# Second expert layer: results gated and summed in sorted tiles in SBUF, then scattered by adding transfers into an output that already holds X

## The edit

In the second layer alone, VectorE no longer copies the results out for SyncE to store. It multiplies each of the three results of a turn by its gate (zero for the rows of the tile that belong to another expert) and adds it into the sorted tile in SBUF. The gates in sorted order are made on TensorE by 32 further small matmuls, from the gate split into three bf16 parts. X is stored to the output before the layer, and GpSimd scatters the 32 sorted tiles with adding transfers (`compute_op=ALU.add`) to the tokens' rows there, tile k as soon as the turns that can touch it are done. The store to `routed_out`, the gather back, and the final multiply and store go. Some semaphores are shared by the two layers.

```diff
@@ SyncE
             experts(1)
-            keep_normed(ffn[1])
-            routed_tiles(ffn[1])
             for g in range(NG):
                 a, b = g * GT, (g + 1) * GT
-                sp.wait_ge(ffn[1].added, g + 1)
+                sp.wait_ge(d_x, g + 1)
                 sp.dma_start(out_tiles[:, a:b, :], X[:, a:b, :]).then_inc(s_out, 16)
-            sp.wait_ge(s_out, 16 * NG)
+            keep_normed(ffn[1])
+            sp.wait_ge(s_added, 16 * NT)
@@ GpSimd, routed(f), after the 32 gathers by source
+                if f.n == 2:
+                    pool.wait_ge(s_out, 16 * NG)
+                    for k in range(NT):
+                        pool.wait_ge(f.y, min(k + E - 1, RT - 1) // 3 + 2)
+                        pool.indirect_dma_start(out=out_rows,
+                                                out_offset=bass.IndirectOffsetOnAxis(ap=source[:, k:k + 1], axis=0),
+                                                in_=sorted_y[:, k, :], in_offset=None,
+                                                compute_op=ALU.add).then_inc(s_added, 16)
+                    return
                 pool.wait_ge(f.stored, 16 * (RT // 3 + 1))
@@ GpSimd, before routed(ffn[1])
+            pool.iota(first_slot, [[P, RT]], base=-P * (E - 1), channel_multiplier=1,
+                      allow_small_or_imprecise_dtypes=True).then_inc(s_tables, 1)
+            pool.wait_ge(d_turn.xs, NG)
+            pool.memset(sorted_y, 0.0).then_inc(s_tables, 1)
@@ VectorE, route_ffn
                 dve.wait_ge(f.routed, 2)
-                dve.wait_ge(f.source_ps, 1)
+                if n == 1:
+                    ch.link(V.tensor_copy(gate_part[:, 0], gate[:, :]))
+                    ch.link(V.tensor_tensor(gate_rest, gate[:, :], gate_part[:, 0], ALU.subtract))
+                    ch.link(V.tensor_copy(gate_part[:, 1], gate_rest))
+                    ch.link(V.tensor_tensor(gate_part[:, 2], gate_rest, gate_part[:, 1], ALU.subtract))
+                    for c in range(3):
+                        last = V.tensor_tensor(gate_hot[:, c], hot_tile, each(gate_part[:, c]), ALU.mult)
+                    last.then_inc(f.to_turn, 1)
+                dve.wait_ge(f.source_ps, f.n)
                 ch.link(V.tensor_scalar(ktab[:, 0:NT], bank[2][:, NT:2 * NT], float(P), None, ALU.mult))
                 V.tensor_tensor(source[:, :], ktab[:, 0:NT], bank[2][:, 0:NT], ALU.add).then_inc(f.source, 1)
+                if n == 1:
+                    reached_now = kcmp[:, :, :]
...
+                    ch.link(V.tensor_tensor(inside, inside, highest, ALU.mult))
+                    dve.wait_ge(f.gate_ps, 1)
+                    ch.link(V.tensor_copy(gate_slot, bank[1][:, 0:NT]))
+                    for c in range(1, 3):
+                        ch.link(V.tensor_tensor(gate_slot, gate_slot, bank[1][:, c * NT:(c + 1) * NT], ALU.add))
@@ VectorE, tiles(i): one turn
                     if turned is not None:
                         turned_tiles(i + 1, turned=turned)
+                    if n == 1:
+                        three = dve.value_load(etab[0:1, bass.ds(i, 1)], min_val=0, max_val=E ** 3 - 1)
+                        behind = [three % E, three // E % E, three // (E * E)]
+                        for s in range(3):
+                            last = V.tensor_tensor(gate_pair[:, s:s + 1], inside_at(i * 3 + s),
+                                                   gate_at(i * 3 + s + behind[s]), ALU.mult)
+                            ch.step(last)
+                        ch.wait()
+                        apart(dve, f.y_ps, i + 1)
+                        for s in range(3):
+                            row = y_at(i * 3 + s + behind[s])
+                            last = V.scalar_tensor_tensor(out=row, in0=bank[7][:, s * P:(s + 1) * P],
+                                                          scalar=gate_pair[:, s:s + 1], in1=row, op0=ALU.mult,
+                                                          op1=ALU.add)
+                            ch.link(last)
+                        dve.sem_inc(f.y, 1)
+                        return
                     dve.wait_ge(f.stored, i * 16 + 16)
                     dve.wait_ge(f.y_ps, i + 1)
                     V.tensor_copy(ry, bank[7][:, 0:3 * P].rearrange("p (s d) -> p s d", s=3)).then_inc(f.y, 1)
@@ VectorE, at the end
             route_ffn(ffn[1], 1)
-            for g in range(NG):
-                gathered_group(ffn[1], g)
-                dve.sem_inc(ffn[1].added, 1)
@@ TensorE, route_ffn, behind the 32 matmuls that make source
+                if n == 1:
+                    pe_.wait_ge(f.to_turn, 3)
+                    for j in range(NT):
+                        q, r = j // R8, j % R8
+                        last = mm(bank[1][:, 0:3 * NT], hot_place[:, q, :, r], gate_hot[:, :, q, :, r],
+                                  start=(j == 0), stop=(j == NT - 1))
+                    last.then_inc(f.gate_ps, 1)
```

More of the change, by code:

```diff
@@ L109, in hybrid_kernel @@
         Y = r_zs[:, 1, :].rearrange("p (j d) -> p j d", j=NT)
+        gate_hot = r_zs[:, 1, 0:3 * NT * NT // 2].bitcast(BF16).rearrange("p (c q k r) -> p c q k r", c=3,
+                                                                          q=NT // R8, r=R8)
+        padded_y = r_delta[:, :, :].rearrange("p b t -> p (b t)")[:, 0:(RT + E - 1) * P].rearrange(
+            "p (k d) -> p k d", d=D)
+        sorted_y = padded_y[:, E - 1:E - 1 + NT, :]
         XA = r_delta[:, 0, :].rearrange("p (j d) -> p j d", j=NT)
@@ L117, in hybrid_kernel @@
         ktab = early[:, 1856:1856 + RT]
+        bound = early[:, 2496:2496 + RT * (E - 1)].rearrange("p (k e) -> p k e", e=E - 1)
+        lowest, highest, slot_no, inside = (early[:, 2784 + k * RT:2784 + (k + 1) * RT] for k in range(4))
+        gate_part = early[:, 2944:2944 + 3 * NT // 2].bitcast(BF16).rearrange("p (c j) -> p c j", c=3)
+        gate_rest = early[:, 2992:2992 + NT]
+        gate_slot = early[:, 3024:3024 + NT]
+        padded_gate = early[:, 3024 - (E - 1):3024 + RT]
+        gate_pair = early[:, 3072:3072 + 3]
+        first_slot = early[:, 3080:3080 + RT]
         bff2_s = early[0:3, 2048:2048 + D]
@@ L300, in __init__ @@
                 self.xT = sem(f"{tag}_xT")
+        gathered = [sem(f"f_gathered{g}") for g in range(NG)]
+        shifted, exps, kept = sem("f_shifted"), sem("f_exps"), sem("f_kept")
+        hot_tile_made, source_ps, source_made = sem("f_hot_tile"), sem("f_source_ps"), sem("f_source")
         class Ffn:
             def __init__(self, l):
+                self.n = l + 1
                 self.turn = Turn(f"f{l}")
@@ L306, in __init__ @@
                 self.logits_s = sem(f"f{l}_logits_s")
-                self.shifted = sem(f"f{l}_shifted")
-                self.exps = sem(f"f{l}_exps")
+                self.shifted = shifted
+                self.exps = exps
                 self.to_turn = sem(f"f{l}_to_turn")
@@ L313, in __init__ @@
                 self.routed = sem(f"f{l}_routed")
-                self.kept = sem(f"f{l}_kept")
-                self.hot_tile = sem(f"f{l}_hot_tile")
+                self.kept = kept
+                self.hot_tile = hot_tile_made
                 self.tile_ids = sem(f"f{l}_tile_ids")
                 self.hot_place = sem(f"f{l}_hot_place")
-                self.source_ps = sem(f"f{l}_source_ps")
-                self.source = sem(f"f{l}_source")
+                self.source_ps = source_ps
+                self.source = source_made
                 self.loaded = [sem(f"f{l}_loaded{u}") for u in range(2)]
@@ L325, in __init__ @@
                 self.y_ps = sem(f"f{l}_y_ps")
+                self.gate_ps = sem(f"f{l}_gate_ps")
                 self.y = sem(f"f{l}_y")
                 self.stored = sem(f"f{l}_stored")
-                self.gathered = [sem(f"f{l}_gathered{g}") for g in range(NG)]
-                self.added = sem(f"f{l}_added")
         ffn = [Ffn(0), Ffn(1)]
@@ L376, in hybrid_kernel @@
         s_out = sem("s_out")
+        s_added = sem("s_added")
         x_tiles = x_in.rearrange("b (h p) d -> p (b h) d", p=P)
         out_tiles = out.rearrange("b (h p) d -> p (b h) d", p=P)
+        out_rows = out.rearrange("b s d -> (b s) d")
         def col(v, axis=1):
@@ L582, in routed @@
             def routed(f):
-                pool.wait_ge(f.source, 1)
-                pool.wait_ge(f.kept, 16)
+                pool.wait_ge(f.source, f.n)
+                pool.wait_ge(f.kept, 16 * f.n)
                 for i in range(TURNS):
@@ L598, in routed @@
                                                                                 axis=0)).then_inc(
-                                                f.gathered[j // GT], 16)
+                                                gathered[j // GT], 16)
             routed(ffn[0])
@@ L688, in route_ffn @@
             def route_ffn(f):
-                act.wait_ge(f.shifted, 1)
+                act.wait_ge(f.shifted, f.n)
                 A(pe, pe, ACT.Exp).then_inc(f.exps, 1)
```

(39 more changed lines are left out.)

## The computation

```python
def _L0_ffn_ref(x, Wg, W1, W2):
    ...
    xt = x.reshape(T, D)
    logits = xt @ Wg
    probs = jax.nn.softmax(logits, axis=-1)
    pT = probs.T
    _, top_idx = jax.lax.top_k(pT, cap)
    ...
    tok2exp = jnp.where(assigned, jnp.argmax(masked, axis=0), jnp.argmax(pT, axis=0))
    weights = jnp.take_along_axis(probs, tok2exp[:, None], axis=1)[:, 0]
    out = jnp.zeros_like(xt)
    for e in range(E):
        gate = jnp.where(tok2exp == e, weights, 0.0)
        h = jax.nn.gelu(xt @ W1[e], approximate=False) @ W2[e]
        out = out + gate[:, None] * h
    return out.reshape(B, S, D)
...
x = x + attention(layernorm(x))
x = x + _L0_ffn_ref(layernorm(x), Wg, W1, W2)
x = x + mamba_and_dense_block(x)
x = x + _L0_ffn_ref(layernorm(x), Wg, W1, W2)
```

## Where the time went without the edit

| | before |
|---|---|
| median of 3 runs | 896.06 us (894.95 to 896.78) |
| profiled execution, its own time | 896.11 us |
| its span in the trace | 894.0 us |
| busy: TensorE / VectorE / ScalarE / GpSimd | 650.4 / 687.1 / 556.4 / 444.5 us |
| software DMA queue (the indirect transfers) | 4096 packets, 8.40 MB, 3.8% of 16 engines' span |
| hardware DMA queue | 57866 packets, 53.30 MB, 20.3% |

### One profiled run, no edit

The page is one execution under the profiler, slowest core; times in us unless marked ns, Lnnn a source line. Parts: engine busy times, 40 slices in busy tenths (PEclk is TensorE's granted clock), DMA queues, the critical chain, the costliest instruction groups (busy, mean ns, idle before and its releaser), DMA issues.

```text
span 894.0 us, 14483 instructions
## 1 busy us (share of the span) xinstructions
PE 650.4 (73%) x4509; PEld 529.7 (59%) x4510; DVE 687.1 (77%) x1736; ACT 556.4 (62%) x1183; POOL 444.5 (50%) x301
## 2 busy tenths in 40 slices
PE   3897116875989688989899999989899971168600
PEld 2687005862433377878788888878777760058600
DVE  7785884547987699999999999999987758845322
ACT  1565502333789999999999999999455635023200
POOL 4000005717400299899999989898510000057174
PEclk9999555996999799999999999999999995559955
DMA  8100301322100133333333333334400003013233
GB/s 230 14 0 1 95 0 44 104 69 53 36 2 8 38 102 109 98 107 102 103 105 103 104 101 107 100 109 124 131 1 2 1 1 94 0 42 105 69 100 83
DMA packets 62024, 62.48 MB, mean 70 GB/s; under 512 B 9415, under 2 KB 43018, under 8 KB 61962
## 3 DMA queue, kind: packets, MB, share of 16 engines
q1 hardware_dynamic: 57866, 53.30, 20.3%
q0 software_dynamic: 4096, 8.40, 3.8%
HBM read 50.01 MB, written 11.67 MB: 69 GB/s over the span
## 4 chain that ended last, share of the span: by engine, by line
ACT 36%; PE 31%; DVE 16%; POOL 6%; issue 6%; DMA 3%; DVEq 0%; POOLq 0%; SPq 0%; ACTq 0%
ACT work L823 16%; ACT dBuT L806 8%; ACT wfold L806 7%; PE bank L1563 5%; POOL r_zs L596 5%; DVE work L1036 4%; PE decay_ps L1572 4%; PE bank L1794 3%; PE bank L1782 1%; PE decay_ps L1782 1%; POOL work L617 1%; PE decay_ps L1739 1%; PE bank L1621 1%; PE decay_ps L1655 1%; PE bank L1611 1%
## 5 line engine op out<-in xcount | busy, mean ns | idle before, releaser
L1321 DVE TENSOR_TENSOR_SCAN work<-work,decay_ps 128x1024 f32<-128x1024 f32 x128 | 291.3, 2276 | 7.0 <-issue 3.1
L617 POOL TENSOR_TENSOR work<-work,C_bc 128x1024 f32<-128x1024 f32 x86 | 204.3, 2378 | 14.4 <-DVE work L1321 10.2
L591 POOL DMA_INDIRECT work<-normed_rows,source x64 | 61.1, 955 | 264.2 <-DVE source L1153 245.3
L823 ACT ACTIVATE work<-r_delta,Aneg 128x510 f32<-128x510 f32 x256 | 170.0, 716 | 1.6 <-DVE work L1304 1.0
L1709 PE MATMUL bank<-ident,work 128*128 128x128 f32 x1024 | 132.8, 273 | 0.1
L1709 PEld LDWEIGHTS bank<-ident,work 128*128 128x128 f32 x1024 | 116.1, 141 | 0.3 <-POOL work L617 0.3
L617 POOL TENSOR_TENSOR work<-work,win_s 128x1024 f32<-128x1024 f32 x42 | 99.9, 2378 | 6.9 <-DVE work L1321 4.9
L596 POOL DMA_INDIRECT r_zs<-routed_out,pos x64 | 60.7, 949 | 52.9 <-DMA routed_out<-work 34.0
L806 ACT ACTIVATE wfold<-duT,B_T 128x256 f32<-128x256 f32 x192 | 83.2, 502 | 0.1
L806 ACT ACTIVATE dBuT<-duT,B_T 128x256 f32<-128x256 f32 x192 | 83.2, 502 | 0.0
L701 ACT ACTIVATE work<-bank 128x256 f32<-128x256 f32 x78 | 30.0, 384 | 83.5 <-PE bank L1563 80.5
(11 more groups left out here) (292 smaller groups left out, 1400.1 us busy)
## 6 DMA issues: line engine op xcount, KB each, us to landing
C_bc<-routed_out SPq DMA_DIRECT2D x86, 256.0 KB, 3.2
win_s<-routed_out SPq DMA_DIRECT2D x42, 256.0 KB, 3.1
routed_out<-work SPq DMA_DIRECT2D x26, 192.0 KB, 2.1
r_du<-in_L_ffn_W SPq DMA_DIRECT2D x32, 128.0 KB, 3.5
normed_rows<-r_zs SPq DMA_DIRECT2D x2, 2048.0 KB, 8.8
X<-in_L_attn_a_input_data SPq DMA_DIRECT2D x4, 512.0 KB, 6.1
out<-X SPq DMA_DIRECT2D x8, 256.0 KB, 2.3
work<-normed_rows,source POOLq DMA_INDIRECT x64, 2.6
```

The costliest lines, as they stand in the source:

```text
L591: pool.indirect_dma_start(out=xin[:, i % 2, s, :], out_offset=None, in_=normed_rows, in_offset=bass.IndirectOffsetOnAxis(ap=source[:, k:k ...
L617: pool.tensor_tensor(h[:, m % 4], h[:, m % 4], col(C_bc[m % 3]).broadcast_to([P, NB, G]), ALU.mult).then_inc(c_hC, 1)
L823: last = A(o, d, ACT.Exp, scale=Aneg[:, b, n:n + 1])
L1321: V.tensor_tensor_scan(h[:, m % 4].rearrange("p b t -> p (b t)"), decay[:, m % 2].rearrange("p b t -> p (b t)"), decay_ps[:, m % 2].rearra ...
```

## On the chip

The kernel now needs 1.9% more time.

The kernel became slower: 912.61 us (median of 4 runs, 912.07 to 912.84) against 895.95 us for the kernel before, a ratio of 1.0186 with a 95% interval of 1.0173 to 1.0200. The forecast was 884 us, 874 to 898.

The account below looks back on a forecast made before the run. The prediction took GpSimd's transfers to bound the kernel's end. 20 us removed from the path less 8.5 us added made it about 12 us faster: 884 us, range 874 to 898 us.

Parts of the forecast that it names:

- the adding transfers: At the kernel's end, 32 scatters replace 32 gathers of 0.94 us each, about 40 us with gaps; no extra issue cost.
- the time that VectorE would lose in each turn: In the second layer's turns, some 1.5 us more work against 1.4 us waiting: 0.4 us a turn lost, 5 us.
- strongest counter-case: Final scatters take 1.7 us instead of 1.25, reading their destination: 54 us for 32, kernel about 898 us; slower 0.15.
- The later landing: At the kernel's end, an adding transfer's landing was allowed 1 us more than a gather's.
- The pause of 17.1 us before the last transfers: GpSimd's idle time between last sorted fetch and gathers: scatters need not wait for the last turn, so 17.1 us go.
- The gate products ahead of the table of sources: Ahead of `source`, three products of 0.69 us and four small ones add about 2.5 us.
- The last products and the last store: At the kernel's end, VectorE's last four products, 1.1 us, and some 2 us of the last store leave the path.

## Afterwards

### Why the prediction was wrong

The kernel was forecast 12 us faster, at 884 us, and came out 16.7 us slower, at 912.6 us. Two terms of the sum failed: the adding transfers, which entered at the price of gathers, and the time that VectorE would lose in each turn.

**The main cause: an adding scatter costs GpSimd 1.56 us, and it was priced like a gather at 0.94 us.** GpSimd issues 32 of them one after the other at the very end, with 0.30 us between two, so all of it lies on the path: 59.4 us where the gathers took 39.6 us. With nothing changed but the add taken away (plain scatters, X left out of the output) the kernel took 895.15 us in place of 912.61: 17.5 us, more than the whole slowdown. The forecast had this as its strongest counter-case, at 1.7 us a transfer with its gap instead of 1.25, because the destination must be read as well; measured were 1.86 us with the gap. The trace puts the time into GpSimd's own bars, while the DMA engines are 40% busy; whether the reading of the destination is what lengthens them, it does not show. The later landing, for which 1 us was allowed, comes to 0.8 us (3.3 us from issue against 2.5 us for a gather), most of it the longer bar itself.

**The second cause: VectorE had next to no slack in a turn, and the added work was priced too low.** A turn computes three pairs of tile and expert. The forecast added up the products, the accumulations and one register load to 1.5 us more, set them against the 1.4 us that VectorE waited for TensorE in a turn, and estimated 0.4 us lost per turn. Turns went from 3.7 to 5.75 us, 2 us lost. From the end of the copy of the rows to the end of a turn's last work it took 3.0 us instead of 0.7, so 2.3 us were added: between the instructions VectorE's sequencer reads the table entry a second time, about 0.5 us, partly under the copy of the rows, and works out addresses. And the 1.4 us were not free: ahead of the weight copies the same pause stands in both kernels, 1.36 us before, where it ended with TensorE, and 1.42 us after, where VectorE waits for no other engine and its sequencer, among other things, reads the table entry for the first time. With the tiny products out a turn took 5.0 us and the kernel 907.52 us; with the second reading and the addresses out as well, accumulating into fixed tiles, 3.7 us, as before the change, and 902.25 us. That is 10.4 us less than the changed kernel, of which 1 us was there before the layer's first fetch; with plain scatters in both, shorter turns saved 11.4 us (895.15 to 883.72 us). So about 10 us of the time came from the turns, and the accumulations in place of a plain copy cost next to nothing.

**How the slower turns reach the end.** Not by the last turn: the last accumulation ends at 870.3 us, the last scatter is issued at 901.3 us. GpSimd issues all fetches before any scatter, and a fetch waits until TensorE has emptied one of two buffers; these waits grew to 14.0 us, and the last fetch came 14.2 us later than before. With the products out, and then with fixed tiles too, the first scatter came 5.1 and 10.9 us earlier, and the kernel was 5.1 and 10.4 us shorter: nearly one for one. The change also put work on VectorE between the table of sources and the first turn that the forecast did not list (which rows of a tile belong to which expert, and the sorted gates): the first weight copy starts at 798.00 us in place of 789.27 us. It cost the fetches 2 us at most: with turns as short as before, they took 39.8 to 41.1 us from the first to the last, against 39.1 us before the change and 51.1 us after it.

**What held.** The pause of 17.1 us before the last transfers did vanish (0.30 us). The gate products ahead of the table of sources cost 2.2 us on the first fetch where 2.5 us were forecast.

**A smaller miss: the end.** Behind the last transfer 0.5 us went, not about 2. The last products and the last store, which the forecast took off the path, were not on it. In the kernel before, SyncE was through with the last store at 891.0 us, but GpSimd's drain, an instruction at the close of its program, lasted until 893.7 us, 0.3 us before the end of the span. In the changed kernel it lasted until 910.3 of 910.6 us.

The forecast and the trace differ by 19.7 us for the scatters, 6.7 us for the last fetch (forecast 7.5 us later, measured 14.2), 1.6 us for the end and 0.3 us for the pause: 28.3 of the 28.6 us. With plain scatters and short turns together, the kernel took 883.72 us. That this meets the forecast to 0.3 us is partly luck, since its first scatter came 4 us earlier than forecast (832.5 us) and its end did not shrink at all (8.3 us); but it shows that no third cost of weight was missed.

### What to carry to other kernels

Before a gather is turned into an adding scatter, measure one adding transfer on GpSimd: where they are issued one after the other at the end, as here, the difference of 0.6 us is paid for each. When an engine's slack is to be filled, count the registers it reads and the addresses it works out, too: they appear as "issue" and as the sequencer's pieces in the chain, not as busy time, and as long as the engine waits for another they are hidden. A pause that ends with another engine is therefore not all slack: here the engine's own reading and what surrounds it took just as long. A queue that is served in program order passes an earlier delay on, so check what the transfers at its head wait for, not only the new ones behind.

### What the runs showed of the hardware

- An indirect transfer of 128 rows of 512 bytes cost GpSimd 0.98 us as a plain scatter and 0.94 to 0.96 us as a gather, but 1.56 us as an adding scatter. The adding ones used 144 packets each against 32: (7680 - 96 x 32) / 32.
- VectorE's sequencer took 0.30 and 0.20 us at the line that reads a table entry into a register, and left gaps of 0.15 to 0.24 us between two instructions whose addresses stood in registers; with fixed addresses three accumulations of 0.35 us ran in 1.12 us. It worked ahead while an instruction ran: in the run without the products the second reading starts at 822.89 us, during the copy of the rows (822.77 us, 0.56 us long).
- The bar of an indirect transfer on GpSimd ends long before its data land: 1.55 us against 3.3 us from issue to landing. The Trainium skill, page "Perfetto Trace Analysis", section "DMA Instruction — SWDGE (GPSIMD)", states that the profiler's end is the moment at which the last descriptor is written, not when the data have moved; the two numbers agree with that.
- GpSimd's drain at the close ended 8.0 to 8.1 us after its last indirect transfer's bar in the four kernels that end with gathers or plain scatters, and 7.5 us after it in the three that end with adding scatters, and in each the span was over within 0.4 us of it.
